# Cross attention with a mixture of experts: for seven quads of heads the peak goes into the Exp as its bias, and tile 0's output projection accumulates in PSUM

## The chip, the cores and the metric

The kernel runs on the 8 NeuronCores of one Trainium2 chip, each with its own share of the tokens and no exchange between them. A core has TensorE (PE, with its weight loads PEld), VectorE (DVE), ScalarE (ACT), GpSimd (POOL) and SyncE (SP), which issues DMAs. Each works through its own instructions in order, and they meet at semaphores. The metric is the device time of the slowest core in microseconds, as a median of several runs. A profile is one more execution, recorded instruction by instruction.

## The reference, cut to what matters

512 x 8 tokens of width 256 pass through one block: layer norm, an attention whose inputs and weights are rounded to fp8 steps, a projection added to the input, a second layer norm, and a routed feed-forward network (8 experts, 2 chosen, and a shared one).

```python
q = ln(fp8_linear(ln_out, wq)); k = ln(fp8_linear(ln_out, wk)); v = fp8_linear(ln_out, wv)
core = softmax(q @ k * scale) @ v                 # over the 64 tokens of the same sequence
xout = softmax(qx @ kx * scale) @ vx              # qx from ln_out, kx and vx from the condition
catq = fp8(clip(concat(core, xout) / smooth))
x = x + (catq @ wproj) * (in_scale * w_scale)
x = x + moe(layernorm(x))                          # silu(x w1) * (x w3) w2, top 2 of 8, plus shared
```

The softmax is over 64 columns. What is exponentiated is (score - largest score of the row) * scale, and the sum of these exponentials divides them.

## The kernel before

**Tiles, quads and steps.** A core has four tiles of 128 tokens (two sequences of 64). The attention of a tile is cut into four quads of four key heads and the eight query heads that go with them: quads 0 and 1 attend to the tokens themselves, 2 and 3 to the condition. The program is a software pipeline written out by hand: step (t, j) projects quad j of tile t, runs the scores and the softmax of the quad before (t1, j1), the values of the one before that (t2, j2), and the output projection of the one before that (t3, j3). The feed-forward network of tile t - 2 is laid between by tables of places. Steps (0,1) to (1,3) hold the softmax of the first seven quads and carry no or little feed-forward work, as its first tile only comes due in step (1,3).

**One step on each engine**, in program order, with the lines of the profile:
- TensorE: projects block 0, transposes the four key heads of the quad before (first transposes, L1165; they wait for VectorE's L836), projects block 1, transposes four query heads (second transposes, which wait for ScalarE's L695), projects block 2, transposes the other four (which wait for GpSimd's L505), transposes probabilities, scores (L1320, into the PSUM bank S_BANK), block 3, values (L1214), output projection (L1364).
- ScalarE: evacuates each projected block (raw, L566) and each transposed one (qkT, L558), then pT, in some steps zT or condT (L644, L651), then Exp (L666), the values' evacuation (vals, L576), eight scaled head outputs (cat, L596), and the normalisation of four heads (L695).
- VectorE: the first part of rounding cat to fp8 (clip, binade, magic), the statistics of twelve heads (L826) with the last two parts of the rounding between them (push L792, pull L797), the peak (smax, L1024), the subtraction (shifted, L1029), parts of the next input's rounding and split (xp, L764 and L772), the row sum (rsum, L1061) and its reciprocal, the normalisation of four heads (L836), and the addition of the output projection to the residual (L1103).
- GpSimd: from the statistics to the reciprocal standard deviations (L483 to L501), four heads (L505), and the probabilities (L515).

**What sets the order.** Nothing but the text: each engine runs its instructions as they are written, and waits for counts of semaphores. S_BANK holds the scores of one quad; once they are read, the same bank takes the output projection of another (256 of its 512 columns), and the next scores wait until that is added to the residual. The projection therefore waits for soft_step, which the subtraction raises:

```python
pe.wait_ge(soft_step, by(16, t1, 4 * j1 + 2))
for i in range(8):
    last = nc.tensor.matmul(bank[S_BANK][:, 0:H], catq[:, i, :], w_proj[:, 8 * j3 + i, :],
                            start=(i == 0), stop=(i == 7))
last.then_inc(o_done, 1)
```

Y_BANK, the bank of the feed-forward output, is free until the first tile's feed-forward network. The weights come in by DMA in the first 65 us; after that only small transfers are left.

## Time and profile before

| | |
|---|---|
| median of 3 runs | 286.41 us (286.35 to 286.79) |
| the profiled execution, its own time | 285.88 us |
| its span, on the slowest core | 284.1 us (all cores: 281.4 to 284.1) |
| TensorE busy | 248.7 us, 88% |
| VectorE busy | 226.4 us, 80% |
| ScalarE busy | 170.3 us, 60% |
| GpSimd busy | 161.4 us, 57% |

The span runs from the first to the last instruction of a core; what lies around it makes up the rest of the device time. Busy shares are means over a long program. Here the first 135 us, with the attention of most tiles, look different from the rest, in which the feed-forward network fills TensorE, so the table is only a start, and a stage has to be read by itself. In a timeline, a row gives the start, the length, the engine, the line, what is written from what, and in brackets how long the engine had been idle and what ended that. Rows of one line that follow each other are drawn together (x8).

### The profile page before, as it was taken

What the parts mean: (1) busy time and instruction counts of PE and PEld (TensorE: products, weight loads), DVE (VectorE), ACT (ScalarE), POOL (GpSimd) and SP (SyncE); (2) the same over time, 40 slices, a digit from 0 to 9 for tenths busy, and PEclk for the clock granted to TensorE, in tenths of its full rate; (3) what the DMA queues carried; (4) which work ended last, traced back from release to release, by engine and by line L of the source; (5) the groups of instructions that cost most, each with busy time, mean ns of one, the idle gap of its engine ahead of it and who ended that gap; (6) DMA issues with size and microseconds to landing.
All of it is one profiled execution on the core that took longest, in us unless ns stands there. A gap on an engine that the chain in (4) does not pass through costs nothing.

```text
span 284.1 us, 6293 instructions; the slowest of 8 cores (281.4 to 284.1 us)
## 1 busy us (share of the span) xinstructions
PE 248.7 (88%) x2071; PEld 183.5 (65%) x2071; DVE 226.4 (80%) x738; ACT 170.3 (60%) x406; POOL 161.4 (57%) x333
## 2 busy tenths in 40 slices
PE   2478599878788799998999999999999989989996
PEld 1125365555546476777777686687776679977995
DVE  6966769999989899999787999996949697674431
ACT  3036489597597958784746686948539577511320
POOL 7436779489596664956656294919293633231141
PEclk9995999999999999999999999999999999997999
DMA  5999999960000400000000001000000000000000
GB/s 110 168 188 250 289 327 231 242 115 2 0 0 5 97 10 2 0 3 0 1 2 0 21 1 39 0 2 3 2 0 18 2 21 0 5 0 2 18 3 18
DMA packets 6896, 15.63 MB, mean 55 GB/s; under 512 B 1424, under 2 KB 3568, under 8 KB 6736
## 3 DMA queue, kind: packets, MB, share of 16 engines
q0 software_dynamic: 2304, 5.24, 11.8%
q1 hardware_dynamic: 4560, 9.99, 11.3%
q8 instruction: 17, 0.28, 0.4%
q14 instruction: 15, 0.12, 0.2%
HBM read 19.60 MB, written 0.52 MB: 71 GB/s over the span
## 4 chain that ended last, share of the span: by engine, by line
PE 36%; DVE 34%; ACT 11%; POOL 8%; issue 8%; DMA 1%; POOLq 0%; DVEq 0%; ACTq 0%
PE bank L1239 13%; DVE stats L826 8%; PE bank L1251 6%; PE bank L1193 4%; ACT qkT L558 4%; DVE raw L836 3%; PE bank L1202 2%; PE bank L1320 2%; PE bank L1214 2%; ACT raw L695 2%; DVE xp L772 2%; ACT cat L596 2%; PE bank L1165 2%; POOL rstd L498 2%; DVE rsum L1061 2%
## 5 line engine op out<-in xcount | busy, mean ns | idle before, releaser
L1202 PE MATMUL bank<-w_attn,xp 128*128 128x512 f16 x192 | 54.1, 410 | 6.9 <-DVE xp L772 6.9
L1239 PE MATMUL bank<-xnT,w_up 128*128 128x128 f32 x448 | 55.3, 278 | 1.9 <-DVE gu L869 1.8
L1239 PEld LDWEIGHTS bank<-xnT,w_up 128*128 128x128 f32 x448 | 52.4, 192 | 4.1 <-DVE gu L869 2.4
L463 POOL TENSOR_TENSOR act_ff<-gu,combs 128x256 f32<-128x256 f32 x28 | 21.4, 768 | 50.8 <-DVE gu L869 33.0
L826 DVE BATCH_NORM_STATS2 stats<-raw 128x6 f32<-128x128 f32 x192 | 41.0, 277 | 4.9 <-ACT raw L566 4.6
L1165 PEld LDWEIGHTS bank<-ident,raw 128*128 128x128 f32 x192 | 23.6, 145 | 24.4 <-DVE raw L836 9.5
L596 ACT ACTIVATE cat<-bank,inv_smooth 128x128 bf16<-128x128 f32 x128 | 35.7, 384 | 5.5 <-PE bank L1214 5.5
L1165 PE MATMUL bank<-ident,raw 128*128 128x128 f32 x192 | 30.5, 284 | 8.7 <-DVE raw L836 5.5
L558 ACT ACTIVATE qkT<-bank,vec,ln_scale 128x512 f32<-128x512 f32 x48 | 37.8, 790 | 0.3
L566 ACT ACTIVATE raw<-bank 128x512 f32<-128x512 f32 x48 | 29.0, 605 | 12.7 <-PE bank L1202 9.8
L1202 PEld LDWEIGHTS bank<-w_attn,xp 128*128 128x128 f16 x192 | 18.5, 103 | 24.0 <-issue 10.9
L505 POOL TENSOR_SCALAR raw<-raw,rstd,shift 128x128 f32<-128x128 f32 x64 | 32.2, 514 | 1.8
L1193 PE MATMUL bank<-w_kv,condT 128*128 128x512 f32 x64 | 30.7, 602 | 0.0
L1251 PE MATMUL bank<-w_down,act_ff 128*128 128x256 f32 x112 | 30.0, 401 | 0.0
L695 ACT ACTIVATE raw<-raw,shift,rstd 128x128 f32<-128x128 f32 x64 | 26.6, 507 | 5.0 <-POOL shift L501 5.0
L483 POOL TENSOR_TENSOR st_a<-stats 128x12 f32<-128x12 f32 x16 | 3.9, 243 | 44.6 <-DVE stats L826 44.6
L666 ACT ACTIVATE ex<-shifted 128x512 f32<-128x512 f32 x16 | 10.1, 633 | 28.8 <-DVE shifted L1029 28.7
L608 ACT ACTIVATE th<-bank 128x256 f32<-128x256 f32 x28 | 10.9, 391 | 26.9 <-PE bank L1239 26.8
L499 POOL TENSOR_TENSOR rstd<-st_a,minus_half 128x8 f32<-128x8 f32 x16 | 26.8, 1675 | 0.0
L866 DVE SCALAR_TENSOR_TENSOR gu<-th,bank 128x256 f32<-128x256 f32 x28 | 11.6, 416 | 17.3 <-ACT th L608 17.3
L1320 PE MATMUL bank<-qkT 128*64 128x64 f32 x512 | 18.4, 225 | 4.5 <-ACT qkT L558 4.5
L1251 PEld LDWEIGHTS bank<-w_down,act_ff 128*128 128x128 f32 x112 | 20.7, 200 | 2.4
(129 smaller groups left out, 447.4 us busy)
## 6 DMA issues: line engine op xcount, KB each, us to landing
w_attn<-in_w_blocks POOLq DMA_DIRECT2D x12, 256.0 KB, 11.0
w_kv<-in_kv_blocks SPq DMA_DIRECT2D x4, 512.0 KB, 10.4
w_proj<-in_proj_blocks POOLq DMA_DIRECT2D x4, 512.0 KB, 14.2
w_up<-in_w1T SPq DMA_DIRECT2D x1, 1760.0 KB, 16.4
w_up<-in_w3T SPq DMA_DIRECT2D x1, 1760.0 KB, 23.7
w_down<-in_w SPq DMA_DIRECT2D x1, 1664.0 KB, 26.5
xin<-in_x SPq DMA_DIRECT2D x4, 128.0 KB, 4.5
cin<-in_cond SPq DMA_DIRECT2D x4, 128.0 KB, 4.5
```

The source lines that it names most:

```text
L499: pool.tensor_tensor(rstd[:, b, 4:12], st_a[:, 4:12], minus_half[:, 4:12], ALU.pow).then_inc(rstd_step, 1)
L505: last = pool.tensor_scalar(raw[:, b, h, :], raw[:, b, h, :], rstd[:, b, h:h + 1], shift[:, b, h:h + 1], ALU.mult, ALU.add)
L558: act.activation(qkT[:, 4 * blk:4 * blk + 4, :].rearrange("p a b -> p (a b)"), bank[tb][:, :], ACT.Identity, scale=ln_scale[:, (ln - V_QLN ...
L566: act.activation(raw[:, b, 4 * blk:4 * blk + 4, :].rearrange("p a b -> p (a b)"), bank[P_BANK[blk % 2]][:, :], ACT.Copy).then_inc(raw_read ...
L596: last = act.activation(cat[:, j2 % 2, lc, :].rearrange("p (b s) -> p b s", b=2), value_head(lc), ACT.Copy, scale=inv_smooth[:, 8 * j2 + l ...
L695: last = act.activation(raw[:, b, h, :], raw[:, b, h, :], ACT.Identity, scale=rstd[:, b, h:h + 1], bias=shift[:, b, h:h + 1])
L826: last = dve.bn_stats(stats[:, b, h, :], raw[:, b, h, :])
L1165: last = nc.tensor.transpose(dst, raw[:, 1 - b, 4 * blk + i, :], ident[:, :])
L1193: last = nc.tensor.matmul(dst, condT[:, c, :], w_kv[:, j - 2, blk // 3, c, :], start=(c == 0), stop=(c == KC - 1))
L1202: last = nc.tensor.matmul(dst, xp[:, ty, part, c, :], w_attn[:, i, c, :], start=(c == 0 and part == 0), stop=(c == KC - 1 and part == 1))
L1239: last = nc.tensor.matmul(dst, w_up[:, w, c, at:at + P], xnT[:, fu % 2, c, :], start=(c == 0), stop=(c == KC - 1))
L1251: last = nc.tensor.matmul(bank[Y_BANK][:, 0:H], act_ff[:, u % DEPTH, ch, :], w_down[:, 2 * u + ch, :], start=(u == 0 and ch == 0), stop=(u ...
```

## The change

For the first seven quads (`peak_in_exp`, 4 t + j < 7) the 128x512 subtraction goes. VectorE multiplies the eight peaks by minus the scale (`minus_peak`, 128x8), and ScalarE makes eight Exps of 128x64 straight from the scores' bank, each with its column of `minus_peak` as bias. VectorE still sums the finished exponentials. In the steps with these quads push and pull move behind `minus_peak`. The output projections of quads 0 to 4 go to Y_BANK; the four of tile 0 accumulate there (`summed`), so that three of its four additions to the residual go, and the waits are set to match. Everything from quad 7 on, and the feed-forward network, is as before.

```diff
+        def peak_in_exp(t, j):
+            return 4 * t + j < 7
+        def summed(t):
+            return t == 0
+        def o_bank(t, j):
+            return bank[Y_BANK][:, 0:H] if 4 * t + j < 5 else bank[S_BANK][:, 0:H]
...
-                    act.activation(ex[:, :, :], shifted[:, :, :], ACT.Exp, scale=SCALE).then_inc(exp_done, 1)
+                    if peak_in_exp(t1, j1):
+                        for i in range(8):
+                            last = act.activation(ex[:, i, :], bank[S_BANK][:, 64 * i:64 * i + 64], ACT.Exp, scale=SCALE,
+                                                  bias=minus_peak[:, i:i + 1])
+                        last.then_inc(exp_done, 1)
+                    else:
+                        act.activation(ex[:, :, :], shifted[:, :, :], ACT.Exp, scale=SCALE).then_inc(exp_done, 1)
...
-                    dve.tensor_tensor(shifted[:, :, :], sc, smax[:, :].unsqueeze(2).broadcast_to([P, 8, 64]),
-                                      ALU.subtract).then_inc(soft_step, 1)
+                    if peak_in_exp(t1, j1):
+                        dve.tensor_scalar(minus_peak[:, :], smax[:, :], -SCALE, None, ALU.mult).then_inc(soft_step, 1)
+                    else:
+                        dve.tensor_tensor(shifted[:, :, :], sc, smax[:, :].unsqueeze(2).broadcast_to([P, 8, 64]),
+                                          ALU.subtract).then_inc(soft_step, 1)
                 weights_low()
+                if behind_peak:
+                    push()
+                    pull()
...
-                if has(t3, j3):
+                if has(t3, j3) and (j3 == 3 or not summed(t3)):
                     dve.wait_ge(o_done, by(4, t3, j3 + 1))
-                    if j3 == 0:
+                    if j3 == 0 or summed(t3):
                         dve.wait_ge(r_in, by(16, t3, 16))
...
-                    pe.wait_ge(o_added, by(4, t4, j4 + 1))
+                    if 4 * t4 + j4 >= 5:
+                        pe.wait_ge(o_added, by(4, t4, j4 + 1))
...
-                    pe.wait_ge(soft_step, by(16, t1, 4 * j1 + 2))
+                    if (t3, j3) == (1, 0):
+                        pe.wait_ge(o_added, by(4, 0, 4))
+                    elif not summed(t3):
+                        pe.wait_ge(soft_step, by(16, t1, 4 * j1 + 2))
                     for i in range(8):
-                        last = nc.tensor.matmul(bank[S_BANK][:, 0:H], catq[:, i, :], w_proj[:, 8 * j3 + i, :],
-                                                start=(i == 0), stop=(i == 7))
+                        last = nc.tensor.matmul(o_bank(t3, j3), catq[:, i, :], w_proj[:, 8 * j3 + i, :],
+                                                start=(i == 0 and (j3 == 0 or not summed(t3))),
+                                                stop=(i == 7 and (j3 == 3 or not summed(t3))))
```

On VectorE, in step (1,1), the program before reads as follows, from the last of magic (L788) to the row sum:

```order
L788 TENSOR_SCALAR catm<-catm 128x1024
L826 BN_STATS stats<-raw 128x6 x4
L792 TENSOR_TENSOR cat<-cat,catm 128x1024
L826 BN_STATS stats<-raw 128x6 x4
L797 TENSOR_TENSOR catq<-cat,catm 128x1024
L826 BN_STATS stats<-raw 128x6 x4
L1012 TENSOR_SCALAR zln<-xin,ln_mv,ln_r 128x256
L1024 TENSOR_REDUCE smax<-bank 128x8
L1029 TENSOR_TENSOR shifted<-bank,smax 128x512
L764 TENSOR_SCALAR xp<-xq,in_factor 128x128 x2
L1061 TENSOR_REDUCE rsum<-ex 128x8
```

and the changed program, at the same place (its line numbers are some 20 higher):

```order
L806 TENSOR_SCALAR catm<-catm 128x1024
L844 BN_STATS stats<-raw 128x6 x12
L1031 TENSOR_SCALAR zln<-xin,ln_mv,ln_r 128x256
L1045 TENSOR_REDUCE smax<-bank 128x8
L1051 TENSOR_SCALAR minus_peak<-smax 128x8
L810 TENSOR_TENSOR cat<-cat,catm 128x1024
L815 TENSOR_TENSOR catq<-cat,catm 128x1024
L782 TENSOR_SCALAR xp<-xq,in_factor 128x128 x2
L1088 TENSOR_REDUCE rsum<-ex 128x8
```

The two parts of the rounding (push and pull, the TENSOR_TENSORs on cat) have left the statistics and stand between the small multiplication and the next input's xp.

On ScalarE, in step (1,0), from the condition's evacuation to the head normalisation, before:

```order
L651 ACTIVATE condT<-bank 128x256
L666 ACTIVATE ex<-shifted 128x512
L576 ACTIVATE vals<-bank,sigma 128x512
L596 ACTIVATE cat<-bank,inv_smooth 128x128 x8
L695 ACTIVATE raw<-raw,shift,rstd 128x128 x4
```

and now:

```order
L663 ACTIVATE condT<-bank 128x256
L680 ACTIVATE ex<-bank,minus_peak 128x64 x8
L588 ACTIVATE vals<-bank,sigma 128x512
L608 ACTIVATE cat<-bank,inv_smooth 128x128 x8
L713 ACTIVATE raw<-raw,shift,rstd 128x128 x4
```

The order is the same; one Exp has become eight, and it reads the scores' bank instead of the subtraction's result.

## Rows read from the trace of the kernel before

**Rows 1.** the page's busy tenths in 40 slices, VectorE.
```profile
DVE  6966769999989899999787999996949697674431
```

**Rows 2.** groups by line: engine, operation, tiles, shapes, count | busy us, mean ns | idle.
```profile
L596 ACT ACTIVATE cat<-bank,inv_smooth 128x128 bf16<-128x128 f32 x128 | 35.7, 384 | 5.5 <-PE bank L1214 5.5
...
L797 DVE TENSOR_TENSOR catq<-cat,catm 128x1024 bf16<-128x1024 bf16 x16 | 10.9, 680 | 0.1
...
L1029 DVE TENSOR_TENSOR shifted<-bank,smax 128x512 f32<-128x512 f32 x16 | 11.1, 691 | 0.4
...
L666 ACT ACTIVATE ex<-shifted 128x512 f32<-128x512 f32 x16 | 10.1, 633 | 28.8 <-DVE shifted L1029 28.7
...
L1103 DVE SCALAR_TENSOR_TENSOR xres<-bank,out_scale,xres 128x256 f32<-128x256 f32 x12 | 5.7, 475 | 1.6 <-PE bank L1364 1.6
...
L684 ACT ACTIVATE g_ex<-g_sh 128x8 f32<-128x8 f32 x4 | 0.9, 214 | 1.6 <-DVE g_sh L1064 1.5
...
L720 DVE TENSOR_SCALAR ln_scale<-vec 128x4 f32<-128x4 f32 x1 | 0.1, 106 | 0.0
```

**Rows 3.** timeline of VectorE, steps (0,1), (0,2): start, length, engine, line.
```profile
31.45 0.69 DVE L1029 TENSOR_TENSOR shifted<-bank,smax 128x512 f32<-128x512 f32 x1
...
32.83 0.69 DVE L1061 TENSOR_REDUCE rsum<-ex 128x8 f32<-128x512 f32 x1 [0.37 <-ACT ex L666]
...
43.25 0.68 DVE L1061 TENSOR_REDUCE rsum<-ex 128x8 f32<-128x512 f32 x1
```

**Rows 4.** timeline of ScalarE, step (0,2).
```profile
41.11 0.81 ACT L644 ACTIVATE zT<-bank,vec 128x128 f32<-128x128 f32 x2 [1.12 <-PE bank L1123]
```

**Rows 5.** timeline of TensorE, steps (0,2) to (1,0).
```profile
35.37 0.66 PE L1165 MATMUL bank<-ident,raw 128*128 128x128 f32 x4 [2.01 <-DVE raw L836]
...
47.68 0.66 PE L1165 MATMUL bank<-ident,raw 128*128 128x128 f32 x4 [0.48 <-ACT raw L695]
...
51.15 1.15 PE L1320 MATMUL bank<-qkT 128*64 128x64 f32 x32 [0.48 <-ACT qkT L558]
...
58.02 1.02 PE L1202 MATMUL bank<-w_attn,xp 128*128 128x512 f16 x4 [1.73 <-DVE xp L772]
```

**Rows 6.** timeline of VectorE, step (0,3).
```profile
53.15 0.67 DVE L1024 TENSOR_REDUCE smax<-bank 128x8 f32<-128x512 f32 x1
...
54.45 1.06 DVE L764 TENSOR_SCALAR xp<-xq,in_factor 128x128 f16<-128x128 bf16 x6
```

**Rows 7.** timeline of ScalarE, step (1,0).
```profile
65.55 0.39 ACT L651 ACTIVATE condT<-bank 128x256 f32<-128x256 f32 x1 [1.94 <-PE bank L1123]
...
67.14 2.17 ACT L596 ACTIVATE cat<-bank,inv_smooth 128x128 bf16<-128x128 f32 x8
...
69.14 1.68 ACT L695 ACTIVATE raw<-raw,shift,rstd 128x128 f32<-128x128 f32 x4
```

**Rows 8.** timeline of TensorE, step (1,1).
```profile
70.88 0.66 PE L1165 MATMUL bank<-ident,raw 128*128 128x128 f32 x4 [1.13 <-ACT raw L695]
...
74.35 1.15 PE L1320 MATMUL bank<-qkT 128*64 128x64 f32 x32 [0.48 <-ACT qkT L558]
```

**Rows 9.** timeline of VectorE, step (1,1).
```profile
76.91 0.68 DVE L1024 TENSOR_REDUCE smax<-bank 128x8 f32<-128x512 f32 x1
```

**Rows 10.** timeline of TensorE, steps (1,2) and (1,3).
```profile
83.25 0.66 PE L1165 MATMUL bank<-ident,raw 128*128 128x128 f32 x4 [0.23 <-ACT raw L695]
...
98.39 0.41 PE L1123 MATMUL bank<-ident,xn 128*128 128x128 f32 x2 [1.60 <-ACT qkT L558]
...
103.25 0.61 PE L1342 MATMUL bank<-w_gate,xnT 128*128 128x8 f32 x4
```

**Rows 11.** timeline of ScalarE, step (1,2).
```profile
93.09 1.68 ACT L695 ACTIVATE raw<-raw,shift,rstd 128x128 f32<-128x128 f32 x4
```

**Rows 12.** timeline of VectorE, step (1,3).
```profile
103.90 0.17 DVE L1057 TENSOR_REDUCE g_col<-bank 128x1 f32<-128x8 f32 x1
```

**Rows 13.** windows view: length, then busy us of PE, PEld, DVE, ACT, POOL.
```profile
101.50:116.00 14.50, 13.92 (x134) 10.19 (x133) 14.33 (x56) 10.32 (x27) 9.89 (x25) 1.00 0.01 1
```

More of the change, by code:

```diff
@@ L154, in bass_xattn_moe @@
         smax = sb("smax", [P, 8])
+        minus_peak = sb("minus_peak", [P, 8])
         shifted = sb("shifted", [P, 8, 64])
@@ L996, in step @@
                 rank_sum()
+                behind_peak = has(t1, j1) and peak_in_exp(t1, j1)
                 head_stats(0)
-                if j > 0:
+                if j > 0 and not behind_peak:
                     push()
@@ L1001, in step @@
                 head_stats(1)
-                if j > 0:
+                if j > 0 and not behind_peak:
                     pull()
@@ L1016, in step @@
                 if j == 0:
-                    push()
+                    if not behind_peak:
+                        push()
                     weights_high()
-                    pull()
+                    if not behind_peak:
+                        pull()
                 weights_rest()
@@ L1028, in step @@
                     dve.wait_ge(exp_done, by(4, t2, j2 + 1))
-                    dve.tensor_tensor(shifted[:, :, :], sc, smax[:, :].unsqueeze(2).broadcast_to([P, 8, 64]),
-                                      ALU.subtract).then_inc(soft_step, 1)
+                    if peak_in_exp(t1, j1):
[3 more added lines that the diff above has]
+                                          ALU.subtract).then_inc(soft_step, 1)
                 weights_low()
+                if behind_peak:
+                    push()
+                    pull()
                 yhi()
@@ L1102, in step @@
                     dst = x1 if j3 == 3 else xres
-                    dve.scalar_tensor_tensor(dst[:, :], bank[S_BANK][:, 0:H], out_scale[:, :], xres[:, :],
-                                             ALU.mult, ALU.add).then_inc(o_added, 1)
+                    dve.scalar_tensor_tensor(dst[:, :], o_bank(t3, j3), out_scale[:, :], xres[:, :],
+                                             ALU.mult, ALU.add).then_inc(o_added, 4 if summed(t3) else 1)
                 gate_unit("late")
@@ L1258, in spread @@
                         pe.wait_ge(combT_ready, by(1, t - 2, 1))
+                    elif q == 1 and t == 2:
+                        pe.wait_ge(o_added, by(4, 1, 1))
                     elif q == 1 and not last_tile(t - 2):
```

## The prediction

> **What bounds the kernel now.** I read the page's slices first, then the groups by line, then the three timelines of VectorE, ScalarE and TensorE between 30 and 110 us, where all seven changed quads lie. In the slices [rows 1] the reader is to see VectorE at eight tenths or more from the seventh slice to the nineteenth (a slice is 7.1 us, so from 43 to 135 us). By that alone, work taken off VectorE would come off the time. The timelines say less. TensorE stands idle 2.01 us for VectorE's normalised heads (L836) and 1.73 us for the low half of the next input (L772), but at 47.68, 70.88 and 83.25 it waits for ScalarE's heads (L695) instead: 0.48, 1.13 and 0.23 us [rows 5, 8, 10]. So there are two rings of nearly one length. Both run scores, peak, Exp. Then one goes over VectorE (row sum, reciprocal, normalise) to TensorE's first transposes of the next step, the other over ScalarE (value evacuation, eight cat instructions, four head normalisations) to its second transposes; both meet in the qkT evacuations and the next scores. A microsecond saved on one ring and spent on the other can lengthen the step.
>
> **The unit costs.** The subtraction that goes is 691 ns, seven times, and the three additions that go are 475 ns each [rows 2]: 7 x 0.69 + 3 x 0.475 = 6.3 us of VectorE. What comes, minus the peak of 128x8, I put at 0.13 us: the nearest row, an immediate multiply of 128x4, took 106 ns [rows 2]. VectorE does 5.4 us less.
>
> One Exp of 128x512 becomes eight of 128x64 with a bias pointer, read from PSUM. The trace has no such instruction. The nearest is cat (L596): PSUM source, one pointer (its scale), 384 ns for 128 columns, eight of them in 2.17 us [rows 2, 7]. So they start (2.17 - 0.384)/7 = 0.255 us apart and overlap by 0.13 us. A column costs (633 - 214)/504 = 0.83 ns, from the two Exp rows [rows 2]. For 64 columns: 384 - 53 = 331 ns, a start every 0.20 us, and the eighth ends 7 x 0.20 + 0.33 = 1.73 us after the first begins, in place of 0.63 us; ScalarE is taken for 8 x 0.20 = 1.60 us in place of 0.50 us (0.63 less the overlap). Call the 1.73 us T. Low bound: if the pointer costs nothing (214 + 47 = 261 ns, a start every 0.13 us), T is 1.17 us. High bound: no overlap, 8 x 0.331 = 2.65 us. I take 1.73, the row nearest in source, pointer and count.
>
> The Trainium skill ("ScalarE: Activation LUTs", section "What ACT_TABLE_LOAD costs") puts an ACTIVATE with a pointer bias at 280 ns and 0.833 ns a column, and the overlap of two at 93 ns. The length agrees with the row (387 against 384 ns), the overlap does not (93 against 129 ns). By the page's overlap T would be 2.0 us, and that is a rival below; I keep the measured one.
>
> **The moved pair.** push and pull, 0.7 us each (L797: 680 ns [rows 2]), some 1.3 us together with their overlap, stood between the head statistics, ahead of the peak, and now follow minus_peak. They fill the wait for the Exps; but where VectorE had other work there, or where the peak waits for the scores anyway, they only come later. Output projections (L1364) now wait for pull alone, which ends near the place where the subtraction ended: nothing gained or lost.
>
> **Along the steps** (lateness against the trace of before):
> - Step (0,1). The subtraction began at 31.45; the Exps begin at 31.62 and end at 33.35, so the row sum begins at 33.38, not 32.83 [rows 3]. There is no push to hide it. First transposes (35.37, waiting for L836) and the next scores are 0.5 us late.
> - Step (0,2). The Exps stand behind zT (41.11 and 0.81 us [rows 4], 0.53 late): 42.45 to 44.18. Row sum at 44.22 against 43.25 [rows 3]: 0.97 late. Second transposes (47.68) and, since all behind them is packed, the scores (51.15 [rows 5]): 0.6 late.
> - Step (0,3). Without the pair, the statistics end 0.65 us early, so the peak waits only for the scores, whose end moves from 52.30 to 52.90: 52.95 instead of 53.15 [rows 6]. Here VectorE had worked without a gap; now the 0.4 us in front of the peak is idle, and the pair pushes the next input's high half from 54.45 to 55.0. Project (58.02, waiting for L772): 0.55 late.
> - Step (1,0). ScalarE's condT ends at 65.94, 0.6 late; the Exps follow it, to 68.15. The head normalisation (L695) goes from 69.14 to 70.75, 1.6 late: its own 1.1 on top of the 0.5. TensorE's second transposes waited for it already (70.88, 1.13 us idle): 1.57 late, and the scores (74.35) with them [rows 7, 8].
> - Step (1,1). The scores end at 77.07 instead of 75.50. Before, VectorE only came to the peak at 76.91 [rows 9], 1.4 us behind the scores, held by the pair and the addition; now it is there first. Peak at 77.1, 0.2 late. This is where most of the saving on VectorE returns. The Exps end at 79.70 and the row sum waits for them; ScalarE reaches L695 0.65 late, which moves the second transposes (83.25 [rows 10]).
> - Step (1,2). Scores and zT 0.65 late, the Exps behind zT; ScalarE reaches L695 at 93.95 instead of 93.09 [rows 11]: 0.85. Packed from there, it brings the xn transposes (98.39) to 99.2: 0.8 late.
> - Step (1,3). Scores, values and the gate's logits (103.25 [rows 10]) follow TensorE: 0.8 late. The pair hides behind VectorE's own earlier peak. The gate's maximum (L1057, 103.90 [rows 12]) started right as the logits ended; it starts at 104.7.
>
> From there VectorE is the bound (14.33 us busy of this step's 14.5 [rows 13]) and every later step is unchanged, so nothing is left to take the lateness back: the end comes 0.8 us late. On the profiled execution's 285.88 us (span 284.1 and 1.8 around it) that is 286.7; it lies 0.5 below the median of 286.41, to which I add the same: 287.2 us.
>
> The same walk with T = 1.4 gives -0.45 us, with 2.0 +2.2 us: 3.8 us of time per us of T below 1.73, some 5 above, since more steps then fall to ScalarE's ring. It breaks even at T = 1.52. At the bounds: T = 1.17 gives some -1.0, T = 2.65 some +5.5.
>
> **Rivals.**
> A, the forecast: T near 1.6 to 1.9, +0.3 to +1.7. Chance 0.43.
> B, faster, one mechanism: the bias pointer costs less than cat's scale pointer or small Exps overlap more, T under 1.5; then the row sum comes as early as before and VectorE's lead in steps (1,1) to (1,3) stays. -0.2 to -1.0: 285.4 to 286.2. For it: the Exp of 128x8 took only 214 ns. Against it: that one has no pointer. 0.2.
> C, no change: one more slack that I have not seen takes back half a microsecond, as step (1,1) does: 286.7. 0.14.
> D, dearer: the eight overlap by 0.09 us, T = 2.0: +2.2, 288.6; with no overlap, 292. The first is what the Trainium skill's figures, named above, give. 0.18.
> E, VectorE is the only bound and all 5.4 us come off: 281.0. For it the slices; against it TensorE's waits for L695 and the 0.3 to 1 us in which VectorE would then stand before the peak. 0.05.
>
> **How the numbers follow.** A change below 0.2% (0.57 us) can't be told from none. A is split by it into 0.29 slower and 0.14 within; B into 0.15 faster and 0.05 within; C is within, D slower, E faster: faster 0.20, within 0.33, slower 0.47. The range takes A whole, B to T = 1.17 and D at 0.09 us overlap: 285.4 to 288.6, leaving out E, and D beyond. A's own range is 286.7 to 288.1.
>
> **What would show it.** The eight Exps: first start to last end 1.73 us (forecast), under 1.5 (B), 2.0 or more (D). Row sum of the first quad at 33.4. VectorE idle before the peak in steps (0,3) and (1,1), for the scores. TensorE's wait for L695 in step (1,1) nearer 2 us than 1.13. Output projections in tile 0 not waiting for the softmax. I am wrong if ScalarE still stands idle before the head normalisations of tile 1, if VectorE stays gapless, or if the gate's maximum of tile 0 starts before 103.9.

## The result, and the profile after

The changed kernel takes 289.36 us (median of 4, 289.07 to 290.91) against 286.42 us for the kernel before: a ratio of 1.0118, 95% interval 1.0096 to 1.014. It is slower, as forecast, but by 2.9 us and not by 0.8, and outside the forecast range. The profiled execution took 289.47 us, its slowest core 287.8 us (284.1 before). Some executions fall into a slower state, in which the cores of one die show a lower clock; the times and ratios in this document leave those out.

The spans differ more from core to core than they did (281.4 to 284.1 before). Three of the eight, from the view of cores; the last number is TensorE's mean granted clock as a share of 2.4 GHz:

```profile
core 0: 287.8 us, clock 0.976
...
core 6: 284.7 us, clock 0.988
core 7: 284.2 us, clock 0.993
```

And from the page of the slowest core after, VectorE's busy tenths in 40 slices (against [rows 1]) and TensorE's granted clock in tenths:

```profile
DVE  6867548998797999999787899997848697674441
...
PEclk9997979999799999999999999999999999997999
```

The same clock line on the page before:

```profile
PEclk9995999999999999999999999999999999997999
```

A digit below 9 is a slice in which TensorE was granted half its clock for a while. Before, the slowest core had two such places, in the fourth slice and in the fourth from the end. After, it has four: two more, in the sixth and the eleventh slice, which is where the changed quads lie. Such a stretch at half the clock is called a fall below. The prediction read the timelines of three engines there and never this line.

The costs themselves came out nearly as estimated. Groups by line (columns as in [rows 2]):

```profile
L680 ACT ACTIVATE ex<-bank,minus_peak 128x64 f32<-128x64 f32 x56 | 12.2, 334 | 7.6 <-DVE minus_peak L1051 7.6
...
L1130 DVE SCALAR_TENSOR_TENSOR xres<-bank,out_scale,xres 128x256 f32<-128x256 f32 x9 | 4.3, 475 | 1.6 <-PE bank L1397 1.6
...
L1051 DVE TENSOR_SCALAR minus_peak<-smax 128x8 f32<-128x8 f32 x7 | 1.3, 183 | 0.2
```

One small Exp takes 334 ns (331 forecast), minus_peak 183 ns (130 forecast). Eight of them, from the timeline of ScalarE on core 7, steps (0,1) and (1,0), with the head normalisation that follows in the second:

```profile
31.77 1.75 ACT L680 ACTIVATE ex<-bank,minus_peak 128x64 f32<-128x64 f32 x8 [2.18 <-DVE minus_peak L1051]
...
66.77 1.74 ACT L680 ACTIVATE ex<-bank,minus_peak 128x64 f32<-128x64 f32 x8
...
70.91 1.77 ACT L713 ACTIVATE raw<-raw,shift,rstd 128x128 f32<-128x128 f32 x4
```

So T is 1.75 us, where 1.73 was forecast and 1.52 was the break-even: rivals B and D are out.

**Where the time went.** Core 7 of after had one fall of the clock only, in the first 30 us, as the core shown of before had one there too. Its first peak (the start of smax in step (0,1)) stands at 30.84 against 30.72, so what follows is compared with 0.12 us taken off. TensorE on core 7, after (the counterparts are [rows 5, 8, 10]):

```profile
36.09 0.65 PE L1192 MATMUL bank<-ident,raw 128*128 128x128 f32 x4 [2.61 <-DVE raw L854]
...
58.80 1.02 PE L1229 MATMUL bank<-w_attn,xp 128*128 128x512 f16 x4 [1.81 <-DVE xp L790]
...
72.72 0.65 PE L1192 MATMUL bank<-ident,raw 128*128 128x128 f32 x4 [1.92 <-ACT raw L713]
...
84.28 0.66 PE L1192 MATMUL bank<-ident,raw 128*128 128x128 f32 x4
...
99.93 0.44 PE L1150 MATMUL bank<-ident,xn 128*128 128x128 f32 x2 [1.73 <-DVE xn L1011]
...
104.83 0.61 PE L1372 MATMUL bank<-w_gate,xnT 128*128 128x8 f32 x4
```

| place | late, forecast | late, measured |
|---|---|---|
| project of step (1,0) | 0.55 | 0.66 |
| head normalisation (1,0), L695/L713 | 1.6 | 1.65 |
| second transposes (1,1) | 1.57 | 1.72 |
| second transposes (1,2) | 0.65 | 0.91 |
| xn transposes (1,3) | 0.8 | 1.42 |
| gate's logits | 0.8 | 1.46 |
| gate's maximum | 0.8 | 1.58 |

The walk holds to step (1,1) within 0.15 us, is 0.26 short at the second transposes of step (1,2), and breaks at the xn transposes: before, they waited for the qkT evacuation [rows 10], now they wait for VectorE's xn. VectorE shows why. Core 7 after, the peak of step (1,1), then steps (1,2) and (1,3):

```profile
77.39 0.69 DVE L1045 TENSOR_REDUCE smax<-bank 128x8 f32<-128x512 f32 x1 [0.70 <-PE bank L1350]
...
88.94 0.69 DVE L1045 TENSOR_REDUCE smax<-bank 128x8 f32<-128x512 f32 x1 [1.01 <-PE bank L1350]
89.66 0.18 DVE L1051 TENSOR_SCALAR minus_peak<-smax 128x8 f32<-128x8 f32 x1
89.76 0.68 DVE L810 TENSOR_TENSOR cat<-cat,catm 128x1024 bf16<-128x1024 bf16 x1
90.47 0.69 DVE L815 TENSOR_TENSOR catq<-cat,catm 128x1024 bf16<-128x1024 bf16 x1
91.08 1.26 DVE L891 TENSOR_SCALAR xs<-zT,inv_in 128x128 bf16<-128x128 f32 x6
...
99.46 0.41 DVE L1011 TENSOR_SCALAR xn<-x,f_mv,f_r 128x256 f32<-128x256 f32 x1 [0.44 <-POOL f_r L461]
...
102.46 0.67 DVE L1045 TENSOR_REDUCE smax<-bank 128x8 f32<-128x512 f32 x1
...
105.60 0.16 DVE L1084 TENSOR_REDUCE g_col<-bank 128x1 f32<-128x8 f32 x1
```

The same core before:

```profile
89.23 1.27 DVE L873 TENSOR_SCALAR xs<-zT,inv_in 128x128 bf16<-128x128 f32 x6
...
97.36 0.41 DVE L993 TENSOR_SCALAR xn<-x,f_mv,f_r 128x256 f32<-128x256 f32 x1 [0.44 <-POOL f_r L449]
...
101.55 0.67 DVE L1024 TENSOR_REDUCE smax<-bank 128x8 f32<-128x512 f32 x1
```

In step (1,2) VectorE stands idle 1.01 us before the peak and then does the pair (L810, L815) ahead of xs. So xs comes 1.73 us later and xn 1.98. The forecast knew the pair's new place, but followed only TensorE and ScalarE through this step.

The steps account for some 1.6 us on an undisturbed core. The rest is the clock. TensorE on core 0 after, behind its wait in step (0,2) and behind the one in step (1,1):

```profile
35.26 0.66 PE L1192 MATMUL bank<-ident,raw 128*128 128x128 f32 x4 [2.62 <-DVE raw L854]
35.75 1.49 PE L1229 MATMUL bank<-w_attn,xp 128*128 128x512 f16 x4
37.04 1.06 PE L1192 MATMUL bank<-ident,raw 128*128 128x128 f32 x4
37.89 1.87 PE L1229 MATMUL bank<-w_attn,xp 128*128 128x512 f16 x4
...
73.60 1.05 PE L1192 MATMUL bank<-ident,raw 128*128 128x128 f32 x4 [1.94 <-ACT raw L713]
74.44 1.91 PE L1229 MATMUL bank<-w_attn,xp 128*128 128x512 f16 x4
```

Four projections of 128x512 take 1.03 us elsewhere in this trace and 1.87 to 1.91 here; four transposes 0.60, and 1.06 here. The windows view says the same, core 0 and then core 7 (length, busy us of PE, PEld, DVE, ACT, POOL, then the granted clock):

```profile
36.20:39.60 3.40, 3.40 (x12) 1.85 (x11) 1.43 (x7) 1.91 (x3) 1.72 (x3) 0.50 1.01 338
```

```profile
36.10:40.00 3.90, 3.68 (x24) 2.56 (x24) 2.17 (x11) 3.69 (x7) 2.65 (x5) 1.00 0.96 330
```

0.50 is 1.2 GHz. The wait is 2.62 and 2.61 us on these two cores, yet only one of them falls: it is not the wait alone. Of the eight cores, five fall in this step after the change (interval from peak to peak 12.0 to 12.3 us in place of 10.62) and two of eight did before (11.65 in place of 10.05, with a wait of about 2 us). In step (1,1) three fall, none before. Near the end, five fall and one before, behind waits that the change does not touch. Core 0 and core 7, both after, the last tile's input:

```profile
259.24 0.44 PE L1150 MATMUL bank<-ident,xn 128*128 128x128 f32 x2 [0.94 <-DVE xn L1011]
...
260.62 2.96 PE L1278 MATMUL bank<-w_down,act_ff 128*128 128x256 f32 x8
```

```profile
257.30 0.44 PE L1150 MATMUL bank<-ident,xn 128*128 128x128 f32 x2 [0.95 <-DVE xn L1011]
...
258.68 1.97 PE L1278 MATMUL bank<-w_down,act_ff 128*128 128x256 f32 x8
```

Each of these falls costs its core 0.5 to 1.8 us. As the time is that of the slowest core, it is set by the core with the most. The counts are of one execution each, but the mean clocks of the others agree: the slowest core shows 0.970 to 0.976 in each of the four executions of the change, while none of 17 of the kernel before on one chip has a core under 0.982.

### The profile page after: what moved, and what is told of

Same layout as the page of the kernel before. It is cut to its first block, busy times and chain, and to the rows that moved or that the text cites. A ratio compares the mean times of both kernels' runs of the same rounds, so it can differ in the third digit from the quotient of the medians.

```text
span 287.8 us, 6329 instructions; the slowest of 8 cores (284.2 to 287.8 us)
## 1 busy us (share of the span) xinstructions
PE 251.6 (87%) x2071; PEld 185.1 (64%) x2071; DVE 223.5 (78%) x735; ACT 177.9 (62%) x455; POOL 162.7 (57%) x333
## 4 chain that ended last, share of the span: by engine, by line
PE 40%; DVE 31%; ACT 17%; issue 8%; POOL 1%; DMA 1%; DVEq 0%; POOLq 0%; ACTq 0%
PE bank L1266 13%; PE bank L1278 6%; DVE stats L844 5%; ACT qkT L570 5%; PE bank L1350 4%; PE bank L1220 4%; PE bank L1229 3%; PE bank L1192 3%; ACT cat L608 3%; DVE raw L854 3%; DVE xp L790 3%; ACT raw L713 3%; ACT raw L578 3%; PE bank L1241 2%; ACT ex L680 2%
## 5 line engine op out<-in xcount | busy, mean ns | idle before, releaser
L1229 PE MATMUL bank<-w_attn,xp 128*128 128x512 f16 x192 | 55.6, 419 | 7.0 <-DVE xp L790 7.0
L1266 PE MATMUL bank<-xnT,w_up 128*128 128x128 f32 x448 | 56.0, 280 | 2.0 <-DVE gu L887 1.8
L1266 PEld LDWEIGHTS bank<-xnT,w_up 128*128 128x128 f32 x448 | 53.1, 194 | 4.2 <-DVE gu L887 2.4
L1192 PEld LDWEIGHTS bank<-ident,raw 128*128 128x128 f32 x192 | 24.3, 149 | 26.3 <-DVE raw L854 11.2
L1192 PE MATMUL bank<-ident,raw 128*128 128x128 f32 x192 | 31.4, 290 | 9.8 <-DVE raw L854 6.1
L570 ACT ACTIVATE qkT<-bank,vec,ln_scale 128x512 f32<-128x512 f32 x48 | 38.4, 802 | 0.8 <-PE bank L1192 0.5
L517 POOL TENSOR_SCALAR raw<-raw,rstd,shift 128x128 f32<-128x128 f32 x64 | 31.5, 503 | 1.8
L713 ACT ACTIVATE raw<-raw,shift,rstd 128x128 f32<-128x128 f32 x64 | 26.8, 521 | 4.7 <-POOL shift L513 4.7
L1278 PE MATMUL bank<-w_down,act_ff 128*128 128x256 f32 x112 | 29.3, 394 | 0.0
L527 POOL TENSOR_TENSOR probs<-ex,rinv 128x512 f32<-128x512 f32 x16 | 17.6, 1100 | 8.7 <-DVE rinv L1099 8.7
L854 DVE TENSOR_SCALAR raw<-raw,minus_mean,rstd 128x128 f32<-128x128 f32 x64 | 20.4, 381 | 2.1 <-POOL rstd L510 2.1
```

Source lines behind the costliest of these rows:

```text
L517: last = pool.tensor_scalar(raw[:, b, h, :], raw[:, b, h, :], rstd[:, b, h:h + 1], shift[:, b, h:h + 1], ALU.mult, ALU.add)
L570: act.activation(qkT[:, 4 * blk:4 * blk + 4, :].rearrange("p a b -> p (a b)"), bank[tb][:, :], ACT.Identity, scale=ln_scale[:, (ln - V_QLN ...
L713: last = act.activation(raw[:, b, h, :], raw[:, b, h, :], ACT.Identity, scale=rstd[:, b, h:h + 1], bias=shift[:, b, h:h + 1])
L1192: last = nc.tensor.transpose(dst, raw[:, 1 - b, 4 * blk + i, :], ident[:, :])
L1229: last = nc.tensor.matmul(dst, xp[:, ty, part, c, :], w_attn[:, i, c, :], start=(c == 0 and part == 0), stop=(c == KC - 1 and part == 1))
L1266: last = nc.tensor.matmul(dst, w_up[:, w, c, at:at + P], xnT[:, fu % 2, c, :], start=(c == 0), stop=(c == KC - 1))
```

## The experiments

The theory: the changed steps cost about 1.6 us, and the rest comes from TensorE's clock, which falls behind waits, some of them lengthened by the change. The rival: what is slow is the Exps or the pair, and the clock follows from that. The test for it is a filler: matmuls whose result nobody reads, put in front of a wait (the full text in the first diff). It takes nothing from the kernel's own work and changes no line of it, except that before the last tile's xn transposes the wait for ln2_step moves behind two other waits, with the filler between.

**Change with three waits filled.**

```diff
+                def keep_busy(n, dst):
+                    for _ in range(n):
+                        nc.tensor.matmul(dst, xp[:, TQ, 0, 0, :], w_attn[:, 0, 0, 0:dst.shape[-1]], start=True, stop=True)
...
+                if (t, j) == (0, 2):
+                    keep_busy(10, bank[H_BANK][:, :])
                 if has(t1, j1):
                     transpose_qk(0)
...
+                if (t, j) == (1, 1):
+                    keep_busy(8, bank[H_BANK][:, :])
                 if has(t1, j1):
                     transpose_qk(1)
...
-                    pe.wait_ge(ln2_step, by(3, t - 1, 3))
                     pe.wait_ge(combs_ready, by(NB, t - 2, NB))
                     pe.wait_ge(qkT_ready, by(12, t1, 3 * j1 + 3))
+                    if last_tile(t - 1):
+                        keep_busy(8, bank[T_BANK[0]][:, 0:H])
+                    pe.wait_ge(ln2_step, by(3, t - 1, 3))
```

> The changed kernel with idle TensorE time filled: matmuls whose result nobody reads go in front of its first transposes in step (0,2) (10 of 128x512), of its second transposes in step (1,1) (8 of 128x512) and of the last tile's xn transposes (8 of 128x256), where it otherwise waits. Clock theory (most of the unforeseen lateness is TensorE running at its lower clock after those waits): the granted clock stays at its upper level there, steps (0,1) to (0,2) take 10.6 us instead of 12.1 to 12.3 on every core, and the time is 286.0 (between 285.4 and 286.6). Rival (the waits cost, and the lower clock only goes with them): 289.0 to 289.6 as without the fillers.

Measured: 287.58 us, ratio to the kernel before 1.0027 (1.0003 to 1.0051). The falls at the three filled places are gone from all eight cores, and seven of them now show the steps that core 7 showed. Of the 1.18%, 0.9 went. It stays above what was expected, and what remains is the fall in the first 30 us: on the slowest core it lasts until 35.0 us, its first peak stands at 32.4 us and its step to (0,2) takes 11.52 us, while the two cores with the shortest such fall have their first peak at 29.7 and 29.8.

**The kernel before with the same three filled.**

```diff
+                if (t, j) == (0, 2):
+                    keep_busy(8, bank[H_BANK][:, :])
...
+                if (t, j) == (1, 1):
+                    keep_busy(4, bank[H_BANK][:, :])
...
-                    pe.wait_ge(ln2_step, by(3, t - 1, 3))
                     pe.wait_ge(combs_ready, by(NB, t - 2, NB))
                     pe.wait_ge(qkT_ready, by(12, t1, 3 * j1 + 3))
+                    if last_tile(t - 1):
+                        keep_busy(8, bank[T_BANK[0]][:, 0:H])
+                    pe.wait_ge(ln2_step, by(3, t - 1, 3))
```

> The kernel before with the same fillers (8, 4 and 8). Clock theory: the cores that lose 1.65 us in step (0,2) (two of eight) and 1.75 us after the last tile's gate (one of eight) lose them no more; all cores end within 0.6 us, and the time is 284.4 (284.0 to 285.0) instead of 286.4. Rival: 286.2 to 286.6, no change.

Measured: 285.36 us, ratio 0.9955 (0.9927 to 0.9982). It missed the 284.0 to 285.0 that was expected, as the fall in the first 30 us remains here too. By the ratios the kernel before gains half as much as the change: 1.3 us against 2.6. The difference, 1.3 us, is what the change loses to the clock in these places beyond what was lost there already. Each of the three ratios behind it is known to 0.7 us or so, so the difference is known to about 1.2.

**The sum alone.**

```diff
         def peak_in_exp(t, j):
-            return 4 * t + j < 7
+            return False
```

> Of the change only the accumulation of tile 0's output projections in the other bank (three additions fewer on VectorE); subtraction, one Exp and push and pull as before. Ring theory (VectorE's part is a gain, the Exps on ScalarE are the loss): steps (1,0) to (1,2) 0.3 to 1.2 us shorter together, time 285.4 to 286.3. Rival (the additions hide, nothing moves): 286.3 to 286.6. If the second bank itself costs: over 286.8.

Measured: 286.24 us, ratio 0.9978 (0.9955 to 1.0002), and the steps are those of before to 0.02 us (10.06, 12.40, 11.46, 12.31, 10.98, 13.65 us from peak to peak). The time lies in the range of the theory, but its shorter steps did not come: the rival was right. Three additions less, 1.4 us of VectorE, give nothing that can be measured.

**All but the first quad.**

```diff
-            return 4 * t + j < 7
+            return 0 < 4 * t + j < 7
```

> The change without the first quad: Exps with the peak as bias for quads 1 to 6 alone. Clock theory with its trigger in the first quad's exposed Exps (the 0.55 us longer wait before the first transposes): step (0,1) to (0,2) takes 10.05 us as before on most cores, the drop of the clock there is as rare as before, and the time is 287.4 to 288.4. Rival (the lateness comes from all seven quads alike, 0.4 us each): 289.0. Rival (the first quad is nothing): 289.4.

Measured: 287.87 us, ratio 1.0071 (1.0038 to 1.0103), within what was expected. The first step is as before (10.06 us), the wait behind it too, and only one core falls there. From the first peak to the gate's maximum an undisturbed core takes 74.2 us, so the first quad's Exps account for 0.5 of the 1.56. Two cores still fall in step (1,1), one in (1,0) and four near the end, and the slowest core (287.9 us) has two of these. Beside the change's 1.0118 the gain is 0.47%, but the two intervals meet.

**The Exps without the moved pair.**

```diff
-                behind_peak = has(t1, j1) and peak_in_exp(t1, j1)
+                behind_peak = False
```

> The change with push and pull left in their old place between the head statistics; Exps with the peak as bias and the accumulation as changed. Read on cores whose clock does not fall. ScalarE theory (what lengthens the steps is the 1.1 us more of Exps between the peak and the cat instructions): from the first peak to the gate's maximum it takes at least as long as the change's 74.8 us, 74.8 to 76.0, since nothing then covers the Exps. Rival (the pair behind the peak is what lengthens them): 73.3 to 74.0.

Measured in one execution, 290.29 us: 75.0 us from the first peak to the gate's maximum where no fall disturbs it (73.2 before, 74.76 with the change). The Exps by themselves, with the accumulation, cost 1.8 us. TensorE's wait for xp ahead of step (1,0) is 2.4 us here, where the change has 1.8, and four cores fall behind it.

**The moved pair without the Exps** (subtraction and one Exp kept).

```diff
-                    if peak_in_exp(t1, j1):
+                    if False:
                         for i in range(8):
...
-                    if peak_in_exp(t1, j1):
+                    if False:
                         dve.tensor_scalar(minus_peak[:, :], smax[:, :], -SCALE, None, ALU.mult).then_inc(soft_step, 1)
```

> The change with the subtraction and the single Exp back, but with push and pull behind the subtraction and the accumulation as changed. ScalarE theory: step (0,1) to (0,2) 10.05 us, and 73.2 us or less (72.6 to 73.5) from the first peak to the gate's maximum, as before the change (73.2). Rival (pair): 74.2, as with the Exps for quads 1 to 6.

Measured in one execution, 289.77 us, and again 75.0 us undisturbed. My expectation was wrong, and the rival came nearer: the moved pair by itself costs 1.8 us as well (here too the wait ahead of step (1,0) is 2.4 us). Together the two cost 1.56 and not 3.6; that the pair then lies in the wait that the Exps make is the likely reason.

**The kernel before with four waits filled** (beside the three).

```diff
+                if (t, j) == (0, 1):
+                    keep_busy(12, bank[H_BANK][:, :])
                 if (t, j) == (0, 2):
                     keep_busy(8, bank[H_BANK][:, :])
```

> The kernel before with fillers as in the run before (8, 4, 8), and 12 more of 128x512 in front of TensorE's first transposes in step (0,1), where it waits 2.8 to 3.1 us on every core and then runs at its lower clock for 3 to 8 us. Clock theory: the first peak comes at 28.5 to 29.5 us on every core (29.7 to 32 without), the slowest core's span is 281 to 281.8, the time 283.2 (282.8 to 284.0): faster than the kernel before by 1.1%. Rival (the fillers hold up the transposes or the clock falls elsewhere): 285.5 or more.

Measured: 283.65 us (283.49 to 283.91), ratio 0.9925 (0.9901 to 0.9948). On the same chip the kernel before took 285.73. (The waits were read too short and the fall too widely in the expectation: in the trace of before TensorE waits 3.2 to 4.2 us there, and on cores 2 and 3 the clock does not fall behind it.) The page's clock line has no fall left:

```profile
PEclk9999999999999999999999999999999999999999
```

This beats both kernels. It is the kernel before, with none of its work changed.

**The change with four waits filled.**

```diff
+                if (t, j) == (0, 1):
+                    keep_busy(12, bank[H_BANK][:, :])
                 if (t, j) == (0, 2):
                     keep_busy(10, bank[H_BANK][:, :])
```

> The changed kernel with filler matmuls (128x512, read by nobody) in four waits of TensorE, 12 in step (0,1) before the first transposes, 10 in (0,2), 8 in (1,1), and 8 of 128x256 before the last tile's xn transposes. It gives the price of the change where TensorE's clock does not fall. Theory (the steps cost 1.56 us, from the first peak to the gate's maximum, and the rest of the loss was the clock): clock 1.000 on all cores, steps 10.62 11.60 12.27 12.08 11.56 13.52 15.54 us, spans 282.7 to 283.4, device time 1.6 us above the kernel before with the same fillers (283.65), so 285.0 to 285.5, ratio to the kernel before 0.997 to 1.000. Rival (the change costs more than its steps show, in the long part behind tile 0's gate): clock 1.000 and yet 286 or more.

Measured: 286.54 us, ratio 0.9987 (0.9954 to 1.002), a microsecond above what was expected. In the profiled execution one core fell in step (1,0) (13.93 us from peak to peak in place of 12.26), one in step (1,3). The one execution in which all eight cores kept the full clock took 285.45 us, as expected, which speaks against the rival; the others did not reach it.

**The same with the pair back in two steps.**

```diff
-                behind_peak = has(t1, j1) and peak_in_exp(t1, j1)
+                behind_peak = has(t1, j1) and 4 * t1 + j1 < 5
```

> As the changed kernel with its four groups of fillers, but push and pull stand behind the peak only in steps (0,1) to (1,1); in (1,2) and (1,3) they are back among the statistics, as before. Theory (the forecast missed 0.7 us because in (1,2) the pair pushes the row sum and the next layer norm's input back, and in (1,3) it stands in front of the next input and the gate's maximum): the steps up to the peak of (1,2) as in the changed kernel, 10.62 11.60 12.27 12.08 11.56, then 13.6 and 14.6 in place of 13.52 and 15.54, and 2.4 from the seventh peak to the gate's maximum in place of 3.14; first peak to gate's maximum 74.1 us instead of 74.76, device time 0.6 below the changed kernel with the same fillers, 284.4 to 284.9. Rival (the lateness of the Exps alone does it, and the pair's place in these two steps is worth nothing): 74.7 or more and the same time as the other.

Measured: 285.95 us, ratio 0.9992 (0.9966 to 1.0018), not apart from the one above by the interval, and above what was expected: one core fell in step (1,0). The steps came out: 13.61 and 14.63 us in the last two, 2.35 to the gate's maximum, 74.1 from the first peak, on every core that did not fall. That is 0.9 us above before, where the change has 1.56.

**Only the last tile's wait filled, in the change.**

```diff
-                    pe.wait_ge(ln2_step, by(3, t - 1, 3))
                     pe.wait_ge(combs_ready, by(NB, t - 2, NB))
                     pe.wait_ge(qkT_ready, by(12, t1, 3 * j1 + 3))
+                    if last_tile(t - 1):
+                        keep_busy(8, bank[T_BANK[0]][:, 0:H])
+                    pe.wait_ge(ln2_step, by(3, t - 1, 3))
```

> The changed kernel with fillers only in the last tile's stretch (8 matmuls of 128x256 before its xn transposes). Theory (each fall of the clock costs its core 1.5 to 1.8 us, and the last one comes on top of the others on the slowest core): no fall in the last tile's stretch on any core, falls in steps (0,2) and (1,1) on several cores as in the changed kernel, slowest span 285.8 to 286.5 in place of 287.8, device time 287.5 to 288.2, ratio to the kernel before 1.005 (1.003 to 1.008). Rival (the falls in the first two tiles decide alone, and a later one only takes the place of a wait): no gain, 289.

Measured: 288.92 us, ratio 1.0095 (1.0057 to 1.0132), above what was expected. The late fall is gone from all eight cores, but it gave nothing that shows beside the change's 1.0118. The slowest core had lost its time at the start: its first peak stands at 32.44 us, and the steps to (0,2) and (1,1) took 0.9 and 0.5 us more than undisturbed ones.

**A fifth wait filled, without and with the pair back: a miss, and its repair.** The fifth was to be the wait for xp ahead of step (1,0).

```diff
+                if (t, j) == (0, 3):
+                    for _ in range(6):
+                        nc.tensor.matmul(bank[H_BANK][:, :], w_attn[:, 0, 0, 0:P], w_attn[:, 0, 0, 0:512], start=True, stop=True)
                 if has(t, j):
                     project(0)
```

> The changed kernel with fillers in four waits (12, 10 and 8 matmuls of 128x512 in steps (0,1), (0,2), (1,1), 8 of 128x256 in the last tile) and in a fifth, 6 of 128x512 in step (0,3) while TensorE waits 1.82 us for xp (L790); there one core of the kernel with four groups still lost 1.67 us (13.93 in place of 12.26). Theory (what is left above the undisturbed steps is this fall): no interval of 13.9 on any core, spans 282.9 to 283.8, device time 285.1 to 285.7, about 1.6 above the kernel before with its fillers (283.65). Rival (a fall that is prevented in one wait comes in the next one): the median stays at 286.4 or more, with falls in step (1,3) or elsewhere.

> The same five groups of fillers, with push and pull back among the statistics in steps (1,2) and (1,3). Theory: first peak to the gate's maximum 74.1 us on all cores, spans 282.0 to 282.8, device time 284.1 to 284.7, 0.7 below the other kernel of this call and 0.8 above the kernel before with its fillers (283.65): the 0.8 us that was forecast for the steps, once the clock stays up and the pair stands where it hides. Rival: as long as the other.

Measured: 286.77 us (ratio 1.0002, 0.9988 to 1.0016) and 285.89 us (0.9973, 0.9961 to 0.9985). The fillers stood ahead of step (0,3)'s first projection, one step too early, and the wait was as long as ever (core 2 of the first, the core that fell):

```profile
58.28 1.02 PE L1233 MATMUL bank<-w_attn,xp 128*128 128x512 f16 x4 [1.82 <-DVE xp L790]
```

So they say nothing on this wait, and both times missed what was expected. They do say what the pair's place is worth, on one chip and in whole times, falls included: 0.9 us, with intervals that do not meet. In the right place:

```diff
-                if (t, j) == (0, 3):
+                if (t, j) == (1, 0):
```

> The changed kernel with the four groups of fillers and a fifth at the wait for the next input (xp, L790), which lies ahead of the first projection of step (1,0); the fillers of the run before stood one step too early, and the wait stayed empty at 1.82 us. Theory (the last of the lost time is the fall of the clock behind that wait, 1.67 us on one core in eight): no interval of 13.9 on any core, clock 1.000 on all, spans 282.9 to 283.9, device time 285.2 to 285.8, 1.6 to 2.1 above the kernel before with its fillers (283.65). Rival (a fall that is prevented here comes at the next wait, xn in step (1,3), now 1.82 us too): the median stays at 286.4 or more with intervals above 16 or a gate's maximum 4.7 behind the seventh peak.

> The same five groups of fillers with push and pull back among the statistics in steps (1,2) and (1,3). Theory: 74.1 us from the first peak to the gate's maximum on all cores, spans 282.0 to 283.2, device time 284.4 to 285.2, 0.7 below the other kernel of this call. Rival: a fall remains on one core or more and the median is 285.7 or above.

Measured: 285.98 us (ratio 0.9988, 0.9971 to 1.0006) and 284.63 us (0.9947, 0.9928 to 0.9966). The fall in step (1,0) is gone from both. With the pair as in the change, the rival came true, at a lower price than it named: falls stand at the next wait, on three cores (one with four waits filled). Core 2, then core 0, of this kernel:

```profile
99.04 0.41 PE L1150 MATMUL bank<-ident,xn 128*128 128x128 f32 x2 [1.83 <-DVE xn L1011]
...
101.34 3.16 PE L1224 MATMUL bank<-w_kv,condT 128*128 128x512 f32 x4
```

```profile
98.86 0.41 PE L1150 MATMUL bank<-ident,xn 128*128 128x128 f32 x2 [1.82 <-DVE xn L1011]
...
100.72 1.98 PE L1224 MATMUL bank<-w_kv,condT 128*128 128x512 f32 x4
```

With the pair back, that wait is as short as it is in the kernel before with its fillers (1.55 us there too), and all eight cores keep a clock of 0.999 or 1.000 in all six executions. Core 0:

```profile
98.19 0.41 PE L1150 MATMUL bank<-ident,xn 128*128 128x128 f32 x2 [1.55 <-ACT qkT L570]
```

The runs side by side; the second column runs from the first peak to the gate's maximum on cores without a fall, and the columns in the middle count the cores, of eight, on which a fall began in that step of the profiled execution (one execution each; the times of the third and fourth rows are of that one execution too):

| kernel | first peak to gate, undisturbed | (0,2) | (1,0) | (1,1) | (1,3) | last tile | time |
|---|---|---|---|---|---|---|---|
| before | 73.2 | 2 | 0 | 0 | 0 | 1 | 286.42 |
| change | 74.8 | 5 | 0 | 3 | 0 | 5 | 289.36 |
| change, pair not moved | 75.0 | 5 | 4 | 0 | 0 | 8 | 290.29 |
| pair moved, one Exp | 75.0 | 1 | 4 | 0 | 0 | 7 | 289.77 |
| change, three filled | 74.8 | 0 | 0 | 0 | 0 | 0 | 287.58 |
| change, right five filled | 74.8 | 0 | 0 | 0 | 3 | 0 | 285.98 |
| the same, pair back | 74.1 | 0 | 0 | 0 | 0 | 0 | 284.63 |
| before, four filled | 73.2 | 0 | 0 | 0 | 0 | 0 | 283.65 |

## Why the prediction was wrong

**The sum.** The forecast was 0.8 us, the measured loss 2.9. With the clock held, before takes 283.65 us; the change takes 285.45 us where all cores kept it (one execution each with four and with five waits filled; three more with the misplaced fifth took 285.42 to 285.86). So the work itself costs some 1.8 us, of which 1.56 are seen in the steps; where the other 0.2 lie was not found. The remaining 1.1 us of the 2.9 are put down to the clock, beyond what before loses to it. That is a remainder; the fillers in three waits gave 1.3 for the same, from ratios. The times come from several chips, on which the median of the kernel before runs from 285.73 to 286.5 us, so the two parts are known to some tenths at best.

**The step that failed first: the clock, which the prediction does not mention.** It priced each longer wait of TensorE at its length. The sum moved the first transposes by 0.5 us and the second by 1.57, found the lateness partly taken back, and went on. A wait on TensorE has a second price: what follows may run at 1.2 GHz. The rows were there: the page before has two dips in its clock line, and two of eight cores fell in step (0,2) behind a 2-us wait. The Trainium skill has the rule ("TensorE: Matmul & The Clock Gate", section "HAM oscillation — how this bites in real kernels"): waits between groups of matmuls, for DMA in its case, can make each next group start at half the clock. The traces agree in part: 0.50 behind a 2.62-us wait for VectorE, but on five cores of eight and not on each. That this was a cause and not a companion is shown by the fillers: they shorten no step of the work, and took 0.9 of the change's 1.18%, where the kernel before gained 0.45 from the same three. Its rivals turned on T, on an unseen slack or on VectorE, and none of its signs of being wrong appeared (no gap of ScalarE before the head normalisations at 70.91, 82.47 and 94.13, gaps on VectorE, the gate's maximum after 103.9): they tested the walk, and nothing in them tested the clock.

**The step that failed second: (1,2), "Packed from there, it brings the xn transposes to 99.2: 0.8 late".** It took TensorE's releaser there to stay the qkT evacuation. The moved pair stands ahead of xs in VectorE's order, xn at the end of that order came 1.98 us late, and became the releaser: 1.42. With the pair put back in (1,2) and (1,3), the whole walk is 0.9 us late. That is near the 0.8 forecast, but the forecast was worked out for the pair as the change moves it, which gave 1.56. The runs moved it back in both steps at once. By the rows nearly all of it is (1,2), as xn stands ahead of the pair in (1,3).

**"The pair hides behind VectorE's own earlier peak"** in step (1,3) fell with it. That peak came 0.79 us late and not early (102.46 against 101.55), VectorE had no gap behind it, and the gate's maximum started 0.16 us after the logits ended (104.83 + 0.61 against 105.60); before it started as they ended. That is 0.12 us of the whole.

**Right were** the direction, T (1.75 against 1.73), the lateness up to step (1,1) (the first row sum began at 33.43 with the 0.12 taken off, against 33.38), VectorE idle for the scores there (0.70 us before the peak at 77.39), and TensorE's wait for the head normalisation in step (1,1), 1.92 us, where "nearer 2 us than 1.13" was asked. On the overlap of two ACTIVATEs the row was the better guide: the Trainium skill's figure ("ScalarE: Activation LUTs", section "What ACT_TABLE_LOAD costs") gave 2.0 us, and eight took 1.75. One reading of the range is off by its own slope: at 3.8 us of time per us of T, T = 1.17 gives -1.3 and not -1.0, but that end played no part.

**Half right** was VectorE's saving: instructions of 6.3 us left it and 1.3 us came, yet its busy time on the page fell by 2.9 us only (226.4 to 223.5), and where the rest went was not followed up. The three additions gave nothing when tried alone, as the walk implied. Counted as work they were worth 1.4 us, in time nothing; the prediction did not say so of them by themselves.

**What stays open.** Why a core falls and its neighbour does not, with waits equal to 0.01 us. Why the fall near the end hits one core in eight before, five after, and seven or eight in two of the experiments, one execution each, when the waits ahead of it are the same to 0.01 us in all. Filling that wait ends it; what sets its chance was not found. Nor was it tried to fill the wait for xn in step (1,3) while the pair stays moved.

## What to carry to other kernels

Where a kernel leans on TensorE at full clock, price a longer TensorE wait twice: at its length, and at the chance that the matmuls behind it run at half the clock, on the slowest of all cores. Read the clock line and the spans of all cores before the engines' shares: here idle matmuls in four waits gained 0.75%, while a change that took 2.9 us of busy time off VectorE lost 1.18%. And when instructions are moved behind another, follow everything queued behind them on that engine up to the next thing that somebody waits for, as the releaser of a wait may change.

## What the runs showed of the hardware

- The half clock followed waits of TensorE of 2.3 to 2.6 us on one to five cores of eight, waits of 1.8 to 2.05 us on none to four, and, where they were not filled, the two short waits near the end (0.95 and 0.47 us) on one to eight. In step (1,1) a wait of 1.92 us was followed by a fall on three cores in the change, one of 2.05 us with the pair not moved on none; and in step (0,1) two cores of the kernel before kept the full clock behind 3.5 us. The length of a wait alone does not tell.
- With the earlier waits filled, falls stood in later ones: step (1,0) on one core with four waits filled, (1,3) on one core with four and on three with five. That the filling moved them there is not shown, as these are counts of one execution each. With all long waits short or filled, all cores stayed at 0.999 or 1.000 in every execution (four of the kernel before, six of the change with the pair back).
- Eight Exps of 128x64 with a bias pointer, read from PSUM, start 0.20 us apart ((1.75 - 0.334)/7) at 334 ns each: they overlap by 0.13 us, as cat's did.
- VectorE's rounding parts differ in length between the two kernels at the same place: the last part of the next input's rounding (L815 on 128x768) took 1.28 us in step (1,2) of core 7 and 0.69 us before, and cat's first part soon behind it 0.39 in place of 0.94. The two nearly cancel, and the cause of neither was followed up.
